# Attention after a quantised feed-forward: tile 14's rows are transposed behind the second quarter of the last product, and tile 15's rows are scaled behind the fourth exponential

## The chip, the cores and the metric

The program runs on one core of one Trainium2 chip. The metric is the time of one execution on the device in microseconds (us). The engines are named as the profile names them: PE (TensorE, with PEld for its weight loads), DVE (VectorE), ACT (ScalarE), POOL (GpSimd) and SP (SyncE, which here only issues DMAs). Each engine runs its own list of instructions strictly in order. Engines wait for each other by counting semaphores.

## The reference

Four residual steps on `x` of shape (4, 512, 512) with a context `ctx` of shape (4, 512, 128):

```
x = x + graph(ctx, layernorm(x))               # top-k similarity graph, sigmoid, symmetrised
x = x + ffn(layernorm(x))                      # 8-bit activations, ternary weights, SiLU gate,
                                               # Hadamard transform of the inner row, down product
x = x + attention(q=layernorm(x), k=ctx, v=ctx)   # 32 query heads, 8 key heads of 16, softmax
x = x + fp8_product(layernorm(x), w)           # one e4m3 scale for all of x
```

The change lies at the seam of the second and the third step. The attention takes its queries from the normalised rows that the feed-forward has just updated:

```
mean = SUM/512;  rstd = (var + 1e-5) ** -0.5
normalised row = x * rstd - mean * rstd
scores = softmax(q k^T / 4);  out = scores v
```

## The kernel before, in words

The 2048 rows of `x` are 16 tiles of 128 rows (NT = 16), four to a batch. The feed-forward runs as a software pipeline, `tile_step(i, ...)`, in which tile i is multiplied by the gate and up weights while tile i-4 gets its down product. Nothing is scheduled automatically: every engine's list is written out by hand.

After its down product, a tile k goes through a chain over five engines, so that the attention can use it:

1. DVE, `x_updated(k)` (L1486, L1489): adds the product to `x`, sums the row, writes the negated mean (`nm_ok`). The same function counts `x_ok`.
2. ACT, `squares(k)` (L588): sum of squared deviations, with a drain (`sq_ok`).
3. POOL, `spread(k)` (L1087, L1089, L1091): three tiny operations that make `RSTD` and `NBIAS` (`rs_ok`).
4. ACT, `scaled_rows(k)` (L594): the normalised rows into the buffer XN (`n_ok`). `normal(k)` is `squares(k)` and `scaled_rows(k)` one after the other.
5. PE, `normal_turned(k)` (L828): four 128x128 float32 transposes of XN into a PSUM bank (`n_ps`).
6. ACT, a copy of that bank to XNT (L634 in the pipeline, L649 for tile 14, L663 for tile 15; `nt_ok`).
7. POOL, `parts(k)` (L1099 to L1105): splits XNT into three bfloat16 parts (`q_ok`), which SP stores.

The attention is a list of 32 units (4 batches of 8 key heads) and three steps that drain it. In step u, PE interleaves three kinds of work:

- `rows(u, ..., c)` for c = 0 to 7 (L930, two matmuls each): the scores with queries in rows, whose maxima DVE takes (`row_maxima`, L1538, 128x1024 each). They make the shift of the softmax. POOL turns the shift into parts and stores them by DMA (`shift`, L1132 to L1147).
- `scores(u, ..., n)` for n = 0 to 15 (L909, one matmul each): the scores of unit u-2 with keys in rows, for which ACT takes 16 exponentials (L658). Three PSUM banks hold them, so that scores n needs the exponential of n-3 to be over.
- `values(...)` (L950): the weighted sums, from the exponentials.

The seam lies in units 0 to 2. The last two down products are done there: product(14) in unit 0, and product(15) in four quarters (L807, L809) behind `rows` c = 1 to 4 of unit 1. `x_updated(15)` stands on DVE behind the maxima c = 5 of unit 1. Unit 2 is the first that has scores and exponentials, and PE starts its scores once `x_ok` is 16. ACT loads the table of the exponential ahead of the first one (ACT_TABLE_LOAD, L658). POOL does parts(14) and spread(15) in this order in unit 1, then the shift of unit 2, then parts(15).

Of the kernel before, what the change touches and what calls it, by code (L numbers as in the profile page):

```python
# [33 lines left out]
NT = B * S // P  # L34
# [105 lines left out]
def after(i, n):  # L140

    return not isinstance(i, int) or i >= n
# [24 lines left out]
def graph_ffn_attention(nc, stack, mem, base, ps, m, x, ctx_in, wq, wk, gamma, w_gate, w_up, w_down, w_out, eye, had):  # L167
# [160 lines left out]
    def halves(u):  # L328

        few = {27: (0,), 28: (1, 2), 29: (3, 4), 30: (5, 6), 31: (7,)}.get(u, ())  # L330
        if KV + 3 <= u < 27:
            few = ((u - 3) % KV,)
        return [((u - KV - 3) // KV if u < 27 else B - 2, h // 2, h % 2) for h in few]
# [56 lines left out]
    with nc.Block() as block:  # L390
# [64 lines left out]
        def _(act):  # L455
# [129 lines left out]
            def squares(k):  # L585

                act.wait_ge(nm_ok, k + 1)
                act.activation(XN, m["X"][:, k, :], ACT.Square, bias=NMEAN[:, k:k + 1], accum_out=SQ[:, k:k + 1])  # L588
                act.drain().then_inc(sq_ok, 1)  # L589

            def scaled_rows(k):

                act.wait_ge(rs_ok, k + 1)
                act.activation(XN, m["X"][:, k, :], ACT.Identity, bias=NBIAS[:, k:k + 1], scale=RSTD[:, k:k + 1]).then_inc(n_ok, 1)  # L594

            def normal(k):

                squares(k)
                scaled_rows(k)
# [47 lines left out]
            act.wait_ge(q_ok, NT - 2)  # L647
            act.wait_ge(n_ps, NT - 1)
            act.activation(XNT, TC.rearrange("p (a b) -> p a b", a=KT), ACT.Copy).then_inc(nt_ok, 1)  # L649
            normal(NT - 1)  # L650

            def step(u, g, b, head, shift, main, quot):
                if main:
                    if after(u, 4):
                        act.wait_ge(pv_ok, 4 * (u - 3))
                    for n in range(16):
                        act.wait_ge(st_ps, 16 * (u - 2) + n + 1)
                        act.activation(PT[:, g % 2 * TB + n // G, n % G, :], ST[:, BANKS[n], :], ACT.Exp, scale=HD ** -0.5).then_inc(e_ok, 1)  # L658
                        if n == 11 and u == 2:

                            act.wait_ge(q_ok, NT - 1)
                            act.wait_ge(n_ps, NT)
                            act.activation(XNT, TC.rearrange("p (a b) -> p a b", a=KT), ACT.Copy).then_inc(nt_ok, 1)  # L663
                        if quot and n == (8 if head else 10 if u == NG else 6):
                            sums_out(u)
                    for q, t, largest in halves(u):
                        if not largest:
                            k = q * TB + t
                            act.wait_ge(nm4_ok, k + 1)
                            if k:  # L670
                                act.wait_ge(xc_used, k)
                            act.activation(XC, m["X"][:, k, :], ACT.Abs, bias=nm4[:, t:t + 1]).then_inc(xc_ok, 1)
                elif quot:
                    sums_out(u)

            def sums_out(u):
                act.wait_ge(pv_ok, 4 * (u - 2))
                if after(u, 4):
                    act.wait_ge(ot_ps, u - 3)
                act.activation(OT, OUTS(u - 3), ACT.Copy).then_inc(o_ok, 1)  # L680
            units(act, step)
            act.wait_ge(wr_ps, 1)
            act.activation(wo_raw, ps[:, 0:2, :].rearrange("p a b -> p (a b)").bitcast(BF16), ACT.Copy)

        @block.tensor
        def _(pe):
# [112 lines left out]
            def product(k, few=range(IT)):  # L799

                if 0 in few:
                    pe.wait_ge(ht_ok, 4 * (k + 1))
                    if k == 0:
                        pe.wait_ge(cs_ok, 1)
                    else:
                        pe.wait_ge(x_ok, k)
                    pe.matmul(Dn, PICK, CSUM, start=True, stop=False, skip_group_check=True)  # L807
                for q in few:
                    ins = pe.matmul(Dn, HQT[:, q, :], m["WDT"][:, q, :], start=False, stop=q == IT - 1,  # L809
                                    skip_group_check=True)  # L810
                if IT - 1 in few:
                    ins.then_inc(d_ps, 1)

            def inner_turned(k, c):
                pe.wait_ge(hq_ok, 4 * k + c + 1)
                if 4 * k + c >= 1:
                    pe.wait_ge(ht_ok, 4 * k + c)
                for q in range(4):
                    low = HQ[:, c, q * P:(q + 1) * P].bitcast(BF16).rearrange("p (f two) -> p f two", two=2)[:, :, 0]
                    ins = pe.transpose(TA.bitcast(BF16)[:, q * P:(q + 1) * P], low, m["EYEB"])  # L820
                ins.then_inc(ht_ps, 1)

            def normal_turned(k):
                pe.wait_ge(n_ok, k + 1)
                if k >= 1:
                    pe.wait_ge(nt_ok, k)
                for q in range(KT):
                    ins = pe.transpose(TC[:, q * P:(q + 1) * P], XN[:, q * P:(q + 1) * P], m["EYE"])  # L828
                ins.then_inc(n_ps, 1)
# [124 lines left out]
            def last_tiles(u, c):  # L954

                if u == 0:
                    if c == 4:
                        product(NT - 2)
                    if c >= 5:
                        inner_turned(NT - 1, c - 5)  # L960
                    if c == 7:
                        inner_turned(NT - 1, 3)
                elif 1 <= c <= 4:
                    product(NT - 1, range(4 * (c - 1), 4 * c))
                elif c == 6:
                    normal_turned(NT - 2)

            def step(u, g, b, head, shift, main, quot):
                late = lambda t: values(u - 3, (g - 3) % KV, b if g >= 3 else b - 1, t)
                for t in range(TB):  # L970
                    for j in range(G):
                        if main:
                            scores(u, g, b, G * t + j)
                        if head and j % 2 == 0 and (u or t >= 2):
                            rows(u, g, b, 2 * t + j // 2)
                            if u < 2:
                                last_tiles(u, 2 * t + j // 2)
                        if shift and t == 0 and j == 1:
                            pe.wait_ge(mx_ok, 8 * u)
                            pe.transpose(SM[use(g, 0) ^ 1][0:TB * G, 0, 0:P], MX[:, (g - 1) % 2, :, :].rearrange("p j t -> p (j t)"),  # L980
                                         m["EYE"]).then_inc(mt_ps, 1)
                        if head and quot and (t, j) in ((0, 1), (0, 3), (1, 3)):
                            late({(0, 1): 1, (0, 3): 2, (1, 3): 3}[t, j])
                        if not head:
                            drained(u, G * t + j)
                    if u == 2 and t == 1:
                        normal_turned(NT - 1)
                    if head and quot and t == 2:
                        sums_back(u)
                if head and main:  # L990
                    values(u - 2, (g - 2) % KV, b if g >= 2 else b - 1, 0)
# [831 lines left out]
```

## Time and profile before

| | |
|---|---|
| median of 3 runs | 951.35 us (950.1 to 953.25) |
| the profiled execution | 953.18 us |
| its span, first to last instruction | 951.3 us, so 1.88 us lie around it |
| DVE busy | 809.8 us, 85% of the span |
| PE busy | 789.5 us, 83% |
| ACT busy | 693.8 us, 73% |
| POOL busy | 320.8 us, 34% |
| mean granted TensorE clock | 0.921 |

The rows below come from the profiled execution alone, and its times are counted from the start of its span. A difference between two places in the trace is therefore compared with 953.18, and the median of the runs lies 1.83 us under it. The granted clock has two levels in the trace, 1.00 (2.4 GHz) and 0.50 (1.2 GHz); a value between them is a stretch that has some of both.

### The profile page before, as it was taken

How to read it: one execution, taken by the hardware profiler on the slowest of the kernel's cores; microseconds unless marked ns; L12 is line 12 of the kernel's file. 1: busy time of each engine (PE TensorE's matmuls, PEld its weight loads, DVE VectorE, ACT ScalarE, POOL GpSimd, SP SyncE). 2: the span in 40 equal slices, each digit the busy share in tenths (PEclk: the TensorE clock that was granted, in tenths of full speed). 3: DMA queues.
4: the chain of work that ended last, by engine and by line, in shares of the span. 5: the costliest groups of instructions: out<-in, count | busy, mean ns of one | idle time of the engine just before them, and what ended most of it. 6: DMA issues, size and time to landing. Idle time of an engine off the chain costs nothing. (4 is left out here: it accounts for less than half of the span.)

```text
span 951.3 us, 14035 instructions
## 1 busy us (share of the span) xinstructions
PE 789.5 (83%) x4693; PEld 384.7 (40%) x4731; DVE 809.8 (85%) x1257; ACT 693.8 (73%) x1165; POOL 320.8 (34%) x514
## 2 busy tenths in 40 slices
PE   7303077888999999998887999999999999999744
PEld 3102064555666666665632333333333333322222
DVE  5889996889999999999575888888888888999785
ACT  3869778556887887877735777777777777777765
POOL 6153300010543443343235333333343334333324
PEclk9755598989999999999887999999999999999969
DMA  8402240000011011011950322333333332000078
GB/s 312 185 1 93 84 177 0 1 1 1 1 34 34 1 35 34 1 34 35 125 75 23 55 43 43 43 43 43 44 43 44 44 43 43 2 1 2 2 220 134
DMA packets 49527, 51.90 MB, mean 55 GB/s; under 512 B 7600, under 2 KB 38320, under 8 KB 48944
## 3 DMA queue, kind: packets, MB, share of 16 engines
q1 hardware_dynamic: 44080, 46.42, 21.8%
q0 software_dynamic: 5376, 4.59, 3.2%
q8 instruction: 38, 0.62, 0.3%
q14 instruction: 33, 0.27, 0.1%
HBM read 34.34 MB, written 16.25 MB: 53 GB/s over the span
## 5 line engine op out<-in xcount | busy, mean ns | idle before, releaser
L1538 DVE TENSOR_REDUCE mem<-ps 128x2 f32<-128x1024 f32 x256 | 305.5, 1221 | 57.0 <-PE ps L930 52.9
L658 ACT ACTIVATE mem<-ps 128x512 f32<-128x512 f32 x512 | 281.1, 610 | 90.5 <-PE ps L909 87.4
L909 PE MATMUL ps<-mem 99*128 99x512 bf16 x512 | 180.5, 387 | 8.7 <-ACT mem L658 4.6
L930 PE MATMUL ps<-mem 96*128 96x512 bf16 x512 | 156.1, 386 | 4.6 <-DVE mem L1538 4.3
L950 PE MATMUL ps<-mem 128*32 128x512 f32 x1024 | 136.3, 605 | 0.0
L909 PEld LDWEIGHTS ps<-mem 99*128 99x128 bf16 x512 | 48.9, 97 | 175.2 <-ACT mem L658 115.7
L1451 DVE TENSOR_TENSOR mem<-mem 128x1024 f32<-128x1024 f32 x64 | 77.9, 1218 | 0.4
L1452 DVE TENSOR_TENSOR mem<-mem 128x1024 f32<-128x1024 f32 x64 | 77.9, 1217 | 0.0
L878 PE MATMUL ps<-mem 128*128 128x128 f32 x512 | 73.3, 287 | 3.6 <-ACT mem L609 3.6
L867 PE MATMUL ps<-mem 128*128 128x512 bf16 x253 | 67.0, 387 | 5.9 <-DVE mem L1516 5.7
L862 PE MATMUL ps<-mem 128*128 128x512 bf16 x238 | 64.1, 389 | 7.0 <-ACT mem L604 6.0
L878 PEld LDWEIGHTS ps<-mem 128*128 128x128 f32 x512 | 64.2, 196 | 5.6 <-ACT mem L609 4.9
L1160 POOL TENSOR_TENSOR mem<-mem 128x256 f32<-128x256 f32 x32 | 25.1, 786 | 121.9 <-DVE mem L1578 121.9
L930 PEld LDWEIGHTS ps<-mem 96*128 96x128 bf16 x512 | 47.4, 99 | 46.4 <-DVE mem L1538 6.3
L577 ACT ACTIVATE mem<-mem 128x512 f32<-128x512 f32 x64 | 45.2, 730 | 25.9 <-DVE mem L1479 25.9
L1516 DVE TENSOR_TENSOR mem<-mem,ps 128x512 f32<-128x512 f32 x64 | 43.9, 686 | 21.3 <-PE ps L867 12.8
L809 PE MATMUL ps<-mem 128*128 128x512 bf16 x254 | 59.5, 386 | 0.9 <-issue 0.2
L618 ACT ACTIVATE mem<-ps,mem 128x512 f32<-128x512 f32 x64 | 44.8, 700 | 16.4 <-PE ps L862 16.4
L1147 POOL DMA_DIRECT2D mem<-mem x96 | 47.9, 503 | 18.4 <-issue 18.4
L582 ACT ACTIVATE mem<-ps,mem 128x512 bf16<-128x512 int16 x64 | 44.8, 699 | 9.6 <-PE ps L820 8.2
L1087 POOL TENSOR_SCALAR mem<-mem 128x1 f32<-128x1 f32 x16 | 15.3, 957 | 103.7 <-ACTq L589 103.4
L627 ACT ACTIVATE mem<-ps 128x512 f32<-128x512 f32 x64 | 39.1, 611 | 12.1 <-PE ps L878 12.0
(245 smaller groups left out, 1338.9 us busy)
## 6 DMA issues: line engine op xcount, KB each, us to landing
mem<-q_parts SPq DMA_DIRECT2D x96, 128.0 KB, 4.3
q_parts<-mem SPq DMA_DIRECT2D x24, 256.0 KB, 2.9
mem<-in_x SPq DMA_DIRECT2D x4, 1024.0 KB, 10.7
mem<-in_L_ffn_w_gate SPq DMA_DIRECT2D x4, 1024.0 KB, 14.4
mem<-in_L_ffn_w_up SPq DMA_DIRECT2D x4, 1024.0 KB, 6.7
mem<-in_L_ffn_w_down SPq DMA_DIRECT2D x4, 1024.0 KB, 6.6
out<-mem SPq DMA_DIRECT2D x16, 256.0 KB, 3.1
out<-mem POOLq DMA_DIRECT2D x16, 256.0 KB, 3.9
```

What stands on the lines that cost most here:

```text
L658: act.activation(PT[:, g % 2 * TB + n // G, n % G, :], ST[:, BANKS[n], :], ACT.Exp, scale=HD ** -0.5).then_inc(e_ok, 1)
L809: ins = pe.matmul(Dn, HQT[:, q, :], m["WDT"][:, q, :], start=False, stop=q == IT - 1, skip_group_check=True)
L862: ins = pe.matmul(Gp, XQT[:, i % 2, k, :], m["WGT"][:, k, c * 512:(c + 1) * 512], start=k == 0, stop=k == KT - 1)
L867: ins = pe.matmul(Up, XQT[:, i % 2, k, :], m["WUT"][:, k, c * 512:(c + 1) * 512], start=k == 0, stop=k == KT - 1)
L878: ins = pe.matmul(Y[:, c % 2, q * P:(q + 1) * P], ZT[:, c % 2, q, :], m["HAD"], start=True, stop=True)
L909: pe.matmul(ST[:, BANKS[n], :], KS[0:ROWS, d, k, t * P:(t + 1) * P], QS[0:ROWS, d, G * k + j, :], start=True, stop=True).then_inc(st_ps, 1)
L930: ins = pe.matmul(SM[half(u, c)][:, h, :], QS[0:KROWS, d, G * k + 2 * (c % 2) + h, t * P:(t + 1) * P], KS[0:KROWS, d, k, :], start=True, s ...
L950: ins = pe.matmul(OUTS(w)[VW * j:VW * (j + 1), :], V[:, g // 2, t, g % 2, :], PT[:, g % 2 * TB + t, j, :], start=t == 0, stop=t == TB - 1, ...
L1147: pool.dma_start(QS[KROWS + q:KROWS + q + 1, w // 2, G * k:G * k + G, :], NM[:, k, q, :]).then_inc(sh_ok[k], 16)
L1451: v.tensor_tensor(d4[:, :, 0], s4[:, :, 0], s4[:, :, 1], ALU.add)
L1452: v.tensor_tensor(d4[:, :, 1], s4[:, :, 0], s4[:, :, 1], ALU.subtract)
L1538: v.tensor_reduce(MX[:, g % 2, 2 * (c % 2):2 * (c % 2) + 2, c // 2:c // 2 + 1], SM[half(u, c)], AX.X, ALU.max, negate=True).then_inc(mx_ok, 1)
```

## The change

Two pieces of the seam are put elsewhere in the lists of PE and ACT. No instruction is added or removed.

- PE: `normal_turned(14)` stood behind `rows` c = 6 of unit 1. It now stands behind the second quarter of product(15), that is behind `rows` c = 2.
- ACT: `scaled_rows(15)` stood right behind `squares(15)`, ahead of all exponentials. It now stands behind the fourth exponential of unit 2.

```
@@ ACT, behind the copy of tile 14's transposed rows
-            normal(NT - 1)
+            squares(NT - 1)
...
                     for n in range(16):
                         act.wait_ge(st_ps, 16 * (u - 2) + n + 1)
                         act.activation(PT[:, g % 2 * TB + n // G, n % G, :], ST[:, BANKS[n], :], ACT.Exp, scale=HD ** -0.5).then_inc(e_ok, 1)
+                        if n == 3 and u == 2:
+                            scaled_rows(NT - 1)
@@ PE, last_tiles(u, c), unit 1
                 elif 1 <= c <= 4:
                     product(NT - 1, range(4 * (c - 1), 4 * c))
-                elif c == 6:
-                    normal_turned(NT - 2)
+                    if c == 2:
+                        normal_turned(NT - 2)
```

PE's list in unit 1 before, from product(15)'s first instruction (L807) to the first scores of unit 2 (L909). L930 is `rows`, L809 the product, L828 the transposes of tile 14:

```order
L807 MATMUL ps<-mem 128x512
L809 MATMUL ps<-mem 128x512 x4
L930 MATMUL ps<-mem 128x512 x2
L809 MATMUL ps<-mem 128x512 x4
L930 MATMUL ps<-mem 128x512 x2
L809 MATMUL ps<-mem 128x512 x4
L930 MATMUL ps<-mem 128x512 x2
L809 MATMUL ps<-mem 128x512 x4
L930 MATMUL ps<-mem 128x512 x4
L828 MATMUL ps<-mem 128x128 x4
L930 MATMUL ps<-mem 128x512 x2
L909 MATMUL ps<-mem 128x512
```

The same stretch of PE's list now; the program has two more lines above it, so L830 is the transposes, L811 the product, L932 `rows` and L911 the scores:

```order
L809 MATMUL ps<-mem 128x512
L811 MATMUL ps<-mem 128x512 x4
L932 MATMUL ps<-mem 128x512 x2
L811 MATMUL ps<-mem 128x512 x4
L830 MATMUL ps<-mem 128x128 x4
L932 MATMUL ps<-mem 128x512 x2
L811 MATMUL ps<-mem 128x512 x4
L932 MATMUL ps<-mem 128x512 x2
L811 MATMUL ps<-mem 128x512 x4
L932 MATMUL ps<-mem 128x512 x6
L911 MATMUL ps<-mem 128x512
```

The four transposes have moved up by three pairs of L930 and two quarters of the product; the rest stands in the same order.

ACT's list at the end of the feed-forward before, with what each instruction waits for. L588 and L594 are the squares and the scaled rows, first of tile 14 and then of tile 15; L649 and L663 are the copies of their transposed rows:

```order
L588 ACTIVATE mem<-mem 128x512 [waits mean_negated]
L594 ACTIVATE mem<-mem 128x512 [waits rstd]
L649 ACTIVATE mem<-ps 128x512 [waits normal_transposed_ps,parts_ready]
L588 ACTIVATE mem<-mem 128x512 [waits mean_negated]
L594 ACTIVATE mem<-mem 128x512 [waits rstd]
L658 ACT_TABLE_LOAD
L658 ACTIVATE mem<-ps 128x512 [waits scores_in_psum] x12
L663 ACTIVATE mem<-ps 128x512 [waits normal_transposed_ps,parts_ready]
```

And ACT's list now, where L665 is the copy for tile 15:

```order
L588 ACTIVATE mem<-mem 128x512 [waits mean_negated]
L594 ACTIVATE mem<-mem 128x512 [waits rstd]
L649 ACTIVATE mem<-ps 128x512 [waits normal_transposed_ps,parts_ready]
L588 ACTIVATE mem<-mem 128x512 [waits mean_negated]
L658 ACT_TABLE_LOAD
L658 ACTIVATE mem<-ps 128x512 [waits scores_in_psum] x4
L594 ACTIVATE mem<-mem 128x512 [waits rstd]
L658 ACTIVATE mem<-ps 128x512 [waits scores_in_psum] x8
L665 ACTIVATE mem<-ps 128x512 [waits normal_transposed_ps,parts_ready]
```

Tile 15's L594 has gone behind four exponentials. The table load, which itself waits for nothing, follows the squares directly, and no second table load appears.

## Rows read from the trace of the kernel before

**Rows 1.** Stretch, length, busy us (count) of PE, PEld, DVE, ACT, POOL, then clock.

```profile
487.00:529.00 42.00, 34.78 (x139) 12.22 (x140) 27.54 (x30) 21.61 (x40) 19.53 (x39) 0.76 0.08 20
529.00:885.00 356.00, 348.90 (x1995) 112.36 (x1993) 315.19 (x380) 273.23 (x506) 128.22 (x279) 1.00 0.24 35
```

**Rows 2.** Waits from 486 to 530 us: total, times, longest, in us.

```profile
DVE mem L1538 <- PE ps L930: 14.5, 12, 4.6
...
ACT mem L594 <- POOL mem L1091: 6.1, 2, 4.8
```

**Rows 3.** Timeline of ACT: start, us, instruction, and idle time before it.

```profile
488.89 0.81 ACT L594 ACTIVATE mem<-mem 128x512 f32<-128x512 f32 x1 [1.36 <-POOL mem L1091]
497.95 0.60 ACT L649 ACTIVATE mem<-ps 128x512 f32<-128x512 f32 x1 [8.24 <-PE ps L828]
499.02 0.72 ACT L588 ACTIVATE mem<-mem 128x512 f32<-128x512 f32 x1 [0.48 <-DVE mem L1489]
499.65 0.19 ACT L588 ACTIVATION_READ_ACCUMULATOR mem<-mem 128x1 f32 x1
504.58 0.81 ACT L594 ACTIVATE mem<-mem 128x512 f32<-128x512 f32 x1 [4.75 <-POOL mem L1091]
505.42 1.28 ACT L658 ACT_TABLE_LOAD   x1
506.71 2.56 ACT L658 ACTIVATE mem<-ps 128x512 f32<-128x512 f32 x5
```

**Rows 4.** Timeline of POOL around parts(14) and spread(15).

```profile
498.72 0.61 POOL L1099 TENSOR_SCALAR mem<-mem 128x512 bf16<-128x512 f32 x1 [5.04 <-ACT mem L649]
...
503.11 0.19 POOL L1087 TENSOR_SCALAR mem<-mem 128x1 f32<-128x1 f32 x1 [0.20 <-issue]
...
504.36 0.19 POOL L1091 TENSOR_TENSOR mem<-mem 128x1 f32<-128x1 f32 x1
```

**Rows 5.** Timeline of PE in units 1 and 2.

```profile
493.38 0.80 PE L930 MATMUL ps<-mem 96*128 96x512 bf16 x2
...
494.89 0.60 PE L930 MATMUL ps<-mem 96*128 96x512 bf16 x2
...
497.25 0.60 PE L828 MATMUL ps<-mem 128*128 128x128 f32 x4
...
502.44 1.03 PE L930 MATMUL ps<-mem 96*128 96x512 bf16 x2 [0.33 <-DVE mem L1538]
507.36 1.09 PE L909 MATMUL ps<-mem 99*128 99x512 bf16 x2 [3.89 <-ACT mem L658]
508.25 1.06 PE L930 MATMUL ps<-mem 96*128 96x512 bf16 x2
...
511.24 1.06 PE L828 MATMUL ps<-mem 128*128 128x128 f32 x4
512.09 0.63 PE L909 MATMUL ps<-mem 99*128 99x512 bf16 x1
```

**Rows 6.** Timeline of DVE in units 1 and 2.

```profile
494.22 3.82 DVE L1538 TENSOR_REDUCE mem<-ps 128x2 f32<-128x1024 f32 x3 [1.07 <-PE ps L930]
497.96 0.74 DVE L1486 SCALAR_TENSOR_TENSOR mem<-ps,mem 128x512 f32<-128x512 f32 x1
...
498.90 3.48 DVE L1538 TENSOR_REDUCE mem<-ps 128x2 f32<-128x1024 f32 x3
...
509.35 1.23 DVE L1538 TENSOR_REDUCE mem<-ps 128x2 f32<-128x1024 f32 x1 [4.62 <-PE ps L930]
...
513.61 4.76 DVE L1538 TENSOR_REDUCE mem<-ps 128x2 f32<-128x1024 f32 x4 [1.33 <-PE ps L930]
```

**Rows 7.** Granted clock (third number from the right) in three stretches of 1 us.

```profile
493.00:494.00 1.00, 1.00 (x4) 0.36 (x3) 0.15 (x1) 0.00 (x0) 0.68 (x2) 0.60 0.05 8
500.00:501.00 1.00, 0.74 (x3) 0.23 (x3) 1.00 (x2) 0.00 (x0) 0.90 (x1) 0.81 0.00 0
514.00:515.00 1.00, 1.00 (x6) 0.42 (x4) 0.95 (x2) 0.96 (x2) 0.00 (x0) 0.86 0.00 0
```

## The prediction

> **What bounds the kernel now.** I read the stretches first, then the waits, then the timelines of one seam. From 529 to 885 us PE is busy 348.9 of 356 us at full clock, and nothing in that part is touched. In the 42 us before it PE is busy 34.8 us at a mean clock of 0.76 [rows 1]. So the seam is where time can be had, and all that follows shifts with it, because later units wait only for work of earlier units. The waits name two holes: DVE waited up to 4.6 us for `rows`, and ACT up to 4.8 us for POOL ahead of the scaled rows (L594) [rows 2].
>
> The timelines say how they hang together. ACT finishes tile 15's squares at 499.84, stands still for 4.75 us, scales the rows at 504.58, loads its table at 505.42 and starts the first exponential at 506.71 [rows 3]. What it waits for is POOL: parts(14) starts at 498.72, when the copy of tile 14 is there, and only behind it, at 503.11, does spread(15) start, which ends at 504.55 [rows 4]. PE had three banks filled with scores, waits 3.89 us for the first exponential and goes on at 507.36 with scores n = 3. DVE, which needs the `rows` queued behind that matmul, starts its next maxima at 509.35, after 4.62 us [rows 5, 6]. So ACT, behind POOL, sets the pace from 499.8 to 507.4.
>
> **The transposes of tile 14, moved up.** They need the scaled rows of tile 14, which end at 489.70 [rows 3], and their slot now comes at 493.38, where `rows` c = 3 starts today [rows 5]. So they wait for nothing. But PE has no pause there, and what follows is late by what they take. Four such transposes put the next matmul 0.85 us later at half clock (511.24 to 512.09) [rows 5], and I take half of that, 0.43, at full clock. The clock stands at 0.60 between 493 and 494, so it rises at about 493.8 [rows 7]. Two transposes then run at half and two at full clock: 0.64 us. The pair of `rows` behind them starts at 494.02 instead of 493.38, but wholly at full clock, so it takes 0.60 as the pair at 494.89 does, not 0.80 [rows 5]. It ends at 494.62 instead of 494.18: 0.44 us late. The bounds are 0.23 (all at full clock, less the 0.20) and 0.85.
>
> DVE is waiting for just that pair (its maxima start at 494.22 after 1.07 us idle), and from there it works without a hole to 502.38, through x_updated(15) and six more maxima [rows 6]. So these 0.44 us go through on DVE: the squares of tile 15 end at 500.28 and the maxima of unit 2, c = 0, end at 502.82. At 497.25, where the transposes stood, PE saves nothing that counts, as DVE is the later one there [rows 5, 6].
>
> What it buys is POOL. The transposes end at about 494.3, and ACT, idle for 8.24 us ahead of its copy [rows 3], copies in 0.60 us. Parts(14) starts at about 495.0 and takes the 4.39 us that lie between 498.72 and 503.11 [rows 4]. It ends at 499.4, before the squares of tile 15 at 500.28. Spread(15) follows those directly and ends 1.44 us later, at about 501.85 [rows 4].
>
> **The scaled rows of tile 15, moved behind the fourth exponential.** Behind the squares ACT now has the table load, which waits for nothing: 500.35 to 501.63. The first exponential starts at 501.63 instead of 506.71 and ends by 502.25. That is 5.08 us earlier, but PE cannot take all of it. In PE's list `rows` c = 1 stands ahead of scores n = 3, and it waits for the maxima c = 0: 502.44 today, 0.06 behind DVE [rows 5, 6], and 502.88 now. At half clock a pair lasts 1.06 us where one matmul lasts 0.63, so each holds PE for 0.43 us [rows 5]. Scores n = 3 then starts at 502.88 + 0.86 = 503.74 instead of 507.36: **3.6 us gained**. The wait for ACT has become a wait for DVE, which is busy itself.
>
> The scaled rows themselves cost nothing behind the fourth exponential. Scores n = 3 are there at 504.4, the exponential ends at 505.0, spread(15) ended 3 us before, and the scaling (0.81, of which 0.1 overlaps) delays the fifth exponential to about 505.7. That one ends at 506.3 and is needed by scores n = 7, which PE reaches eight half-clock slots behind n = 3, at 507.2. If that cover were gone, 0.7 us would be lost. The transposes of tile 15 follow n = 7 and find the rows ready.
>
> **The clock behind it.** The clock stands at 0.81 between 500 and 501 and at 0.86 between 514 and 515, so it fell at about 500.6 and came back at about 514.3, 3.0 us after the transposes of tile 15 started at 511.24 [rows 5, 7]. From 508.25 on PE has no pause there, and half clock sets the pace. I take it that both stay: it falls at 500.6, and it comes back at the same place of the program, 3.6 us earlier. The bounds of this: it never falls, or it comes back no earlier than today (both below).
>
> **The sum.** 953.18 - 3.6 = 949.6 for an execution such as the profiled one. The median of the runs lies 1.83 us under that execution, so I predict 951.35 - 3.6 = 947.75, **947.8 us**. With 0.23 or 0.85 for the transposes it is 947.5 or 948.2. No DMA is added or put at another place in a queue; POOL's DMAs of the shift of unit 2 follow spread(15) and can only come earlier.
>
> **The rivals.**
>
> *More: the clock stays up.* Without its gap of 3.89 us [rows 5] PE may not fall to half clock at all. Scores n = 3 would then start at 503.3, and DVE's seven maxima c = 1 to 7, 1.19 us apart as the four at 513.61 are [rows 6], would run from 503.5 to 511.8. Today they end at 518.37. That is 6.5 us, 944.8 us; with half of it, where the clock falls but returns early, 946.3. Against it: the clock fell at 500.6, before the gap began at 503.5 [rows 5, 7], and the change thins PE out just ahead of that by taking the transposes away from 497.25. Chance 0.14. The Trainium skill, page "TensorE: Matmul & The Clock Gate", section "HAM oscillation — how this bites in real kernels", says that idle gaps let the array fall back to half rate and that work kept together keeps it warm. By that rule this rival would be the likeliest case; this trace, where the fall comes ahead of the gap, does not bear it out for this place.
>
> *Less: the clock returns late.* If it comes back no earlier than 514.3, PE has 3.6 us more of half clock, some eight slots of 0.43 instead of 0.22 us, 1.7 us. Then 1.9 us are left: 949.5. The clock came back only after 6.9 us of unbroken matmuls, so a place is not sure. Or the head start is partly used up where ACT, with the same 18 operations in unit 2, is the later one. Chance 0.15.
>
> *Nothing.* The attention waits later for something that does not move with the seam. I see no such wait: the next loads of q and k are issued by the count of scores. 951.4. Chance 0.06.
>
> *Slower: PE stands behind the transposes.* PE's list is in order, so if the scaled rows of tile 14 were late, three pairs of `rows`, half of product(15), x_updated(15), and with it everything in unit 2 would stand behind the wait. It decides from 493.38 on, 3.68 us later than the rows are ready today (489.70) [rows 3]. At 3.6 us beyond that (497.0) the gain is gone; at 500.0 the kernel is 3.0 us slower, 954.4. Nothing in the chain of tile 14 is touched, so the chance is 0.04.
>
> **How the numbers follow.** The forecast has 0.61, and its own range is 946.8 to 949.0, from the bounds of the transposes and as much again for the spread of the runs. About 0.3%, 2.85 us, is what a measurement of this kernel can tell from no change, and it is not far from 3.6. I give 0.54 of the forecast's 0.61 to faster, 0.07 to no difference. With the clock rival, faster is 0.68; with the smaller gain and nothing, the same is 0.28; slower 0.04. The range, 945.6 to 949.9, leaves out the full clock rival, nothing and slower.
>
> **What the profile after would show.** The transposes of tile 14 at about 493.4 without a wait; DVE's maxima c = 3 about 0.4 us later than 494.22; parts(14) on POOL at about 495.0, and spread(15) right behind the squares of tile 15; the table load at about 500.4 and the first exponential at about 501.6; scores n = 3 at about 503.8, behind `rows` c = 1 rather than an exponential; no wait of the scaled rows; the 3.89 and 4.62 us gone; the clock back near 510.7. It is wrong if the transposes wait for ACT, if spread(15) is still late so that the fifth exponential waits for it, or if the clock's return does not move.

## The result and the profile after

| | before | changed |
|---|---|---|
| median | 951.59 us (6 runs, 950.1 to 953.6) | 945.66 us (6 runs, 944.6 to 948.97) |
| ratio | | 0.9943, 95% interval 0.9927 to 0.9960 |
| second set of runs, same program | 951.86 us (14 runs) | 947.62 us (6 runs), 0.9961 (0.9949 to 0.9973) |
| the profiled execution, its span | 953.18, 951.3 | 947.66, 945.8 |

The change made the kernel faster: by the ratios, 5.4 us in one set of runs and 3.7 us in the other (the medians differ by 5.9 and 4.2); 3.6 us (0.9962) had been forecast. Four of the first set's six runs lie between 944.6 and 945.8 us, at a mean granted clock of 0.930 to 0.932, and one of the second's (944.79, 0.932), while the other seven lie between 947.4 and 949.6, at 0.922 to 0.927.

The first set's profiled execution is 5.5 us shorter in its span than the one of the prediction. Nearly all of that lies in the seam: the 356 us behind it are the same to 0.1 us of PE's busy time. Two stretches, columns as in [rows 1]:

```profile
487.00:523.50 36.50, 32.54 (x139) 11.90 (x140) 27.26 (x29) 21.17 (x40) 19.56 (x39) 0.86 0.09 23
523.50:879.50 356.00, 348.95 (x1996) 112.41 (x1994) 315.37 (x380) 273.21 (x507) 128.12 (x278) 1.00 0.23 35
```

The seam is 5.5 us shorter for the same work (27.26 us of DVE, against 27.54 in [rows 1]), and its mean clock rose from 0.76 to 0.86. The prediction had expected 3.6 us of the first, and of the second only what comes of 3.6 us less at half clock.

The waits of the seam (total, times, longest):

```profile
DVE mem L1540 <- PE ps L932: 9.4, 12, 1.6
```

The scaled rows of tile 15 no longer wait for POOL; the 4.6 us of DVE [rows 2] are gone, and its longest wait is 1.6 us.

ACT's timeline now; L588 and L594 are still the squares and the scaled rows:

```profile
488.82 0.81 ACT L594 ACTIVATE mem<-mem 128x512 f32<-128x512 f32 x1 [1.35 <-POOL mem L1093]
493.00 0.60 ACT L649 ACTIVATE mem<-ps 128x512 f32<-128x512 f32 x1 [3.36 <-PE ps L830]
498.17 0.72 ACT L588 ACTIVATE mem<-mem 128x512 f32<-128x512 f32 x1 [4.58 <-DVE mem L1491]
...
499.07 1.28 ACT L658 ACT_TABLE_LOAD   x1
500.37 1.57 ACT L658 ACTIVATE mem<-ps 128x512 f32<-128x512 f32 x3
503.09 0.60 ACT L658 ACTIVATE mem<-ps 128x512 f32<-128x512 f32 x1 [1.15 <-PE ps L911]
503.58 0.80 ACT L594 ACTIVATE mem<-mem 128x512 f32<-128x512 f32 x1
504.29 1.59 ACT L658 ACTIVATE mem<-ps 128x512 f32<-128x512 f32 x3
```

The first exponential starts 2.20 us behind the start of the squares; before it was 7.69 [rows 3]. After three exponentials ACT waits 1.15 us for PE (L911), where PE had waited 3.89 us for ACT [rows 5]. The scaled rows start without a wait.

POOL around parts(14) and spread(15), against [rows 4]:

```profile
493.77 0.61 POOL L1101 TENSOR_SCALAR mem<-mem 128x512 bf16<-128x512 f32 x1 [0.15 <-ACT mem L649]
...
499.10 0.19 POOL L1089 TENSOR_SCALAR mem<-mem 128x1 f32<-128x1 f32 x1 [1.01 <-ACTq L589]
```

Parts(14) ends at 498.09, ahead of the squares of tile 15 (498.99). POOL stands idle for 1.01 us, and spread(15) follows the squares.

PE and DVE, against [rows 5] and [rows 6]:

```profile
492.30 0.60 PE L830 MATMUL ps<-mem 128*128 128x128 f32 x4
...
501.59 1.04 PE L932 MATMUL ps<-mem 96*128 96x512 bf16 x2 [0.64 <-DVE mem L1540]
502.42 1.06 PE L911 MATMUL ps<-mem 99*128 99x512 bf16 x2
...
506.26 1.06 PE L830 MATMUL ps<-mem 128*128 128x128 f32 x4
```

```profile
493.37 3.82 DVE L1540 TENSOR_REDUCE mem<-ps 128x2 f32<-128x1024 f32 x3 [0.51 <-PE ps L932]
497.11 0.74 DVE L1488 SCALAR_TENSOR_TENSOR mem<-ps,mem 128x512 f32<-128x512 f32 x1
...
498.05 3.48 DVE L1540 TENSOR_REDUCE mem<-ps 128x2 f32<-128x1024 f32 x3
...
502.66 1.23 DVE L1540 TENSOR_REDUCE mem<-ps 128x2 f32<-128x1024 f32 x1 [0.95 <-PE ps L932]
```

Scores n = 3 (502.42) stand right behind `rows` c = 1, which waited for DVE's maxima c = 0, over at 501.53. The hole of 4.62 us on DVE has become one of 0.95.

The granted clock, against [rows 7]:

```profile
491.00:492.00 1.00, 1.00 (x5) 0.44 (x4) 0.36 (x1) 0.00 (x0) 0.31 (x2) 0.84 0.00 0
498.00:499.00 1.00, 0.34 (x1) 0.04 (x1) 1.00 (x2) 0.81 (x2) 0.09 (x1) 1.00 0.00 0
499.00:500.00 1.00, 0.58 (x3) 0.22 (x3) 1.00 (x2) 0.93 (x1) 0.76 (x2) 1.00 0.03 8
500.00:501.00 1.00, 0.72 (x4) 0.11 (x2) 1.00 (x2) 0.99 (x3) 0.42 (x2) 1.00 0.10 25
501.00:502.00 1.00, 0.41 (x2) 0.14 (x3) 0.71 (x2) 0.94 (x2) 0.20 (x1) 0.78 0.00 0
508.00:509.00 1.00, 1.00 (x5) 0.42 (x4) 0.40 (x1) 0.56 (x2) 0.00 (x0) 0.80 0.00 0
```

It came back at about 491.3 in unit 1 (493.8 before), fell at about 501.6 and came back at about 508.4: 6.8 us of half clock behind 500 us, where there had been 13.7. Ahead of the fall PE was busy for 0.34, 0.58 and 0.72 of each microsecond. The kernel before had a thin place there too:

```profile
499.00:500.00 1.00, 0.19 (x1) 0.00 (x0) 1.00 (x1) 0.81 (x2) 0.59 (x2) 1.00 0.00 0
```

Up to scores n = 3, the places that the prediction named came 1.1 to 1.3 us ahead of their forecast times (the first exponential at 500.37 instead of 501.63, scores n = 3 at 502.42 instead of 503.74). The half clock of unit 1 was 3.4 us here, and 6.8 us in the execution that the forecast was worked out from.

### The profile page after: what moved, and what is told of

Same layout as the page of the kernel before. It is cut to its first block and busy times, and to the rows that moved or that the text cites. A ratio compares the mean times of both kernels' runs of the same rounds, so it can differ in the third digit from the quotient of the medians.

```text
span 945.8 us, 14073 instructions
## 1 busy us (share of the span) xinstructions
PE 790.9 (84%) x4731; PEld 384.1 (41%) x4731; DVE 810.0 (86%) x1257; ACT 693.4 (73%) x1165; POOL 321.1 (34%) x514
## 5 line engine op out<-in xcount | busy, mean ns | idle before, releaser
L911 PE MATMUL ps<-mem 99*128 99x512 bf16 x512 | 179.5, 385 | 4.6 <-ACT mem L658 0.6
L932 PE MATMUL ps<-mem 96*128 96x512 bf16 x512 | 155.5, 385 | 5.4 <-DVE mem L1540 5.0
L911 PEld LDWEIGHTS ps<-mem 99*128 99x128 bf16 x512 | 48.9, 97 | 170.3 <-ACT mem L658 110.8
L869 PE MATMUL ps<-mem 128*128 128x512 bf16 x256 | 67.5, 387 | 5.6 <-DVE mem L1518 5.5
L864 PE MATMUL ps<-mem 128*128 128x512 bf16 x256 | 66.8, 384 | 5.8 <-ACT mem L604 5.8
L932 PEld LDWEIGHTS ps<-mem 96*128 96x128 bf16 x512 | 47.2, 99 | 46.8 <-DVE mem L1540 7.5
L811 PE MATMUL ps<-mem 128*128 128x512 bf16 x256 | 59.2, 383 | 0.0
## 6 DMA issues: line engine op xcount, KB each, us to landing
mem<-in_x SPq DMA_DIRECT2D x4, 1024.0 KB, 10.2
```

What stands on the lines that cost most here:

```text
L864: ins = pe.matmul(Gp, XQT[:, i % 2, k, :], m["WGT"][:, k, c * 512:(c + 1) * 512], start=k == 0, stop=k == KT - 1)
L869: ins = pe.matmul(Up, XQT[:, i % 2, k, :], m["WUT"][:, k, c * 512:(c + 1) * 512], start=k == 0, stop=k == KT - 1)
L911: pe.matmul(ST[:, BANKS[n], :], KS[0:ROWS, d, k, t * P:(t + 1) * P], QS[0:ROWS, d, G * k + j, :], start=True, stop=True).then_inc(st_ps, 1)
L932: ins = pe.matmul(SM[half(u, c)][:, h, :], QS[0:KROWS, d, G * k + 2 * (c % 2) + h, t * P:(t + 1) * P], KS[0:KROWS, d, k, :], start=True, s ...
```

## The experiments

To compare executions that start the seam at different times, the table counts from the start of tile 14's squares (the L588 ahead of the L594 in [rows 3]). The stretches go to x_updated(15) on DVE; from the start of tile 15's squares to the first exponential; from the first to the 13th exponential, the first one behind the copy of tile 15; and over the whole seam, from the first squares to the 13th exponential. "Half clock" is the length of the half-clock stretch in unit 1 and of the one in unit 2, worked out from the granted clock in steps of a quarter of a microsecond. What lies behind the 13th exponential took 434.9 to 435.5 us in all twelve profiles. What lies ahead of the seam varied more: tile 14's squares started between 485.3 and 488.8 us, although only the last kernel tried ("filled in unit 1 too") has anything new ahead of them. So up to 3.5 us between two executions do not come from the seam, and the ratios, from 5 to 12 runs each, carry that.

| kernel | ratio (95%) | to x_updated(15) | squares(15) to 1st exp | 1st to 13th exp | seam | half clock |
|---|---|---|---|---|---|---|
| before | | 11.23 | 7.69 | 9.36 | 29.34 | 6.8, 13.7 |
| before, second profile | | 10.01 | 7.70 | 8.87 | 27.64 | 3.4, 10.2 |
| changed | 0.9943 (0.9927 to 0.9960) | 10.44 | 2.20 | 10.37 | 24.07 | 3.4, 6.8 |
| changed, second profile | 0.9961 (0.9949 to 0.9973) | 10.44 | 2.19 | 8.73 | 22.42 | 3.4, 3.4 |
| scaled rows only | 0.9947 (0.9931 to 0.9962) | 11.20 | 2.19 | 9.48 | 23.93 | 6.8, 6.8 |
| transposes only | 0.9976 (0.9966 to 0.9987) | 11.79 | 4.32 | 9.26 | 26.42 | 6.8, 10.2 |
| table early | 0.9954 (0.9940 to 0.9968) | 10.45 | 0.92 | 11.64 | 24.06 | 3.4, 6.8 |
| transposes behind c = 5 | 0.9935 (0.9919 to 0.9951) | 9.88 | 2.19 | 8.73 | 21.86 | 3.4, 3.4 |
| filled | 0.9941 (0.9928 to 0.9954) | 10.45 | 2.19 | 7.58 | 21.28 | 3.4, none |
| filled, c = 5 | 0.9935 (0.9917 to 0.9953) | 10.00 | 2.20 | 7.76 | 21.02 | 3.4, none |
| filled more | 0.9907 (0.9892 to 0.9922) | 8.55 | 2.19 | 8.20 | 20.00 | none, none |
| filled before | 0.9981 (0.9970 to 0.9992) | 11.31 | 7.70 | 6.44 | 26.51 | 6.8, none |

**The changed kernel again.** No edit.

> The changed kernel once more, unchanged, for a second profiled execution. If the extra gain over the forecast (about 5.4 us for the ratio against 3.6) is a matter of where the half clock of the seam happens to lie in an execution, the time of the seam before the first scores (498.0 us in the first profile after, 498.8 before) should come out different again, by up to 1 us, with the clock rising at another place. If the gain is in the program itself, the first scores start at 498.0 us again. Ratio to before 0.994, between 0.9927 and 0.996, either way.

The first scores do not start elsewhere relative to the seam: x_updated(15) is 10.44 us behind the squares in both. What differs is the clock of unit 2. Here it comes back just ahead of 504 us, after 3.4 us:

```profile
500.00:501.00 1.00, 0.55 (x2) 0.27 (x3) 0.57 (x2) 0.80 (x2) 0.34 (x1) 0.75 0.00 0
503.00:504.00 1.00, 1.00 (x4) 0.41 (x3) 0.80 (x1) 1.00 (x3) 0.44 (x2) 0.54 0.00 0
504.00:505.00 1.00, 1.00 (x9) 0.71 (x7) 0.93 (x2) 0.99 (x3) 1.00 (x3) 1.00 0.02 4
```

DVE's last six maxima of unit 2, from 503.20 on, follow each other without a hole, and the 13th exponential comes 1.64 us sooner behind the first. So the expectation was wrong on the place and right that executions differ. The two profiled executions of the change differ by 2.87 us: 1.14 ahead of the seam, 1.65 in it. The ratio lies at the forecast. Neither profiled execution stands for the median of its set (944.79 us against 947.62, and 947.66 against 945.66).

**The kernel before again.** No edit.

> The kernel before once more, for a second profiled execution. If the pace of the seam depends on where the clock falls and returns in an execution, the stretch from the squares of tile 14 to the 13th exponential (29.3 us in the first profile) comes out different by 0.8 to 2 us; if it is fixed by the program, it is 29.3 us within 0.1.

It is 1.70 us shorter than in the first profile. 1.22 us of this come from unit 1, where the clock was back after 3.4 us instead of 6.8, and 0.49 from unit 2. The wait is the same to 0.01 us:

```profile
498.01 0.72 ACT L588 ACTIVATE mem<-mem 128x512 f32<-128x512 f32 x1 [0.48 <-DVE mem L1489]
...
503.59 0.81 ACT L594 ACTIVATE mem<-mem 128x512 f32<-128x512 f32 x1 [4.76 <-POOL mem L1091]
```

Against this profile the change took 3.57 us off the seam in its first profile and 5.22 in its second; against the profile of the prediction, 5.27 and 6.92. The pair with the same half clock in unit 1 (3.4 us) is this profile and the change's first. In it the forecast's terms can be read one by one: 0.43 us lost up to x_updated(15) (forecast 0.44), 5.50 gained from there to the first exponential (5.52), 1.50 given back up to the 13th (1.48). In unit 2 the clock came back 1.85 us behind the start of tile 15's transposes here (512.09 against 510.24) and 2.13 in the change.

**The scaled rows only.**

```
-                    if c == 2:
-                        normal_turned(NT - 2)
+                elif c == 6:
+                    normal_turned(NT - 2)
```

> Only the scaled rows of tile 15 are moved behind the fourth exponential; the transposes of tile 14 stay behind rows c = 6. Theory: with parts(14) late, spread(15) ends at about 504.5 us, just when the fourth exponential is over, so the scaled rows wait 0 to 0.5 us there and the first exponential still starts right behind the table load; scores n = 3 start at about 503, and the ratio is that of the whole change within 0.1%, 0.994. The 0.4 us that the transposes cost ahead of product(15) would come back. Rival: the transposes carry the gain, since POOL's order makes spread(15) late; then the fifth exponential waits 2 us or more and the ratio is 0.998 or above.

Spread(15) ends at 504.84, and the fourth exponential at 504.83:

```profile
504.65 0.19 POOL L1093 TENSOR_TENSOR mem<-mem 128x1 f32<-128x1 f32 x1
```

```profile
501.50 1.57 ACT L658 ACTIVATE mem<-ps 128x512 f32<-128x512 f32 x3
504.23 0.60 ACT L658 ACTIVATE mem<-ps 128x512 f32<-128x512 f32 x1 [1.15 <-PE ps L911]
504.88 0.81 ACT L594 ACTIVATE mem<-mem 128x512 f32<-128x512 f32 x1
505.60 1.55 ACT L658 ACTIVATE mem<-ps 128x512 f32<-128x512 f32 x3
```

The scaled rows start 0.05 us behind the exponential. The seam is 23.93 us and the ratio 0.9947. So this piece alone gives the gain of the whole change, as far as the intervals can tell, and the rival (the fifth exponential waits 2 us or more, 0.998) is out.

**The transposes only.**

```
-                elif c == 6:
-                    normal_turned(NT - 2)
+                    if c == 2:
+                        normal_turned(NT - 2)
```

> Only the transposes of tile 14 are moved up; the scaled rows of tile 15 stay ahead of the exponentials. Theory: spread(15) ends 1.4 us behind the squares, the scaled rows take 0.8 us, and the first exponential starts about 2.2 us later than with the whole change, at 502.5 us; PE reaches scores n = 3 at about 503.2 instead of 502.4. So it keeps most of the gain: ratio 0.995, 0.7 us above the whole change. Rival: the move of the scaled rows carries the gain, and this one gives under 1 us (ratio 0.999 or above).

The first exponential comes 4.32 us behind the squares, 2.1 us more than with the whole change, where about 2.2 were expected:

```profile
498.74 0.72 ACT L588 ACTIVATE mem<-mem 128x512 f32<-128x512 f32 x1 [4.57 <-DVE mem L1489]
...
500.94 0.81 ACT L594 ACTIVATE mem<-mem 128x512 f32<-128x512 f32 x1 [1.38 <-POOL mem L1091]
501.77 1.28 ACT L658 ACT_TABLE_LOAD   x1
503.06 2.56 ACT L658 ACTIVATE mem<-ps 128x512 f32<-128x512 f32 x5
```

But the gain, 2.3 us (0.9976), is less than the 4.8 (0.995) expected, and more than the rival's. Scores n = 3 start 6.03 us behind x_updated(15), 0.72 later than with the whole change (5.31), about the 0.8 that were expected. In its profile the transposes cost 0.48 to 0.59 us ahead of x_updated(15) (11.79 against 11.20 to 11.31 of the three kernels without them there that also had 6.8 us of half clock), and the half clock of unit 2 lasted 10.2 us. How much of the missing gain is the clock's is not settled by one profile.

**The table early.**

```
+            act.activation(m["GAM"][:, 1:2], m["GAM"][:, 0:1], ACT.Exp)
             squares(NT - 1)
```

The added line is an exponential of one number a row, whose result nobody reads; ACT loads the table for it.

> The whole change, and an exponential of one element a row into a column that nobody reads any more, ahead of the squares of tile 15, so that the table is loaded there, where ACT waits for DVE. Theory that the maxima c = 0 of unit 2 on DVE and not the first exponential release scores n = 3: the first exponential starts 1.3 us earlier behind the squares, scores n = 3 stay where they are, and the ratio is that of the whole change, 0.995, within 0.1%. Rival that the exponentials are on the path: 1.3 us gained, ratio 0.9935.

The first exponential starts 0.92 us behind the squares instead of 2.20, and the 13th stays where it is: the seam is 24.06 us, against 24.07 in the profile of the change with the same half clock. ACT now waits for PE instead:

```profile
495.75 1.28 ACT L650 ACT_TABLE_LOAD   x1
...
501.22 0.60 ACT L659 ACTIVATE mem<-ps 128x512 f32<-128x512 f32 x1
502.39 1.32 ACT L659 ACTIVATE mem<-ps 128x512 f32<-128x512 f32 x2 [0.58 <-PE ps L912]
505.22 0.60 ACT L659 ACTIVATE mem<-ps 128x512 f32<-128x512 f32 x1 [1.50 <-PE ps L912]
```

Scores n = 3 start 5.30 us behind x_updated(15), against 5.31. So DVE's maxima, and not the exponentials, release them. (Its ratio, 0.9954, lies between the change's two.)

**The kernel before, with PE's hole filled.**

```
+            def filler(n):
+                pe.wait_ge(nt_ok, NT - 1)
+                for q in range(n):
+                    pe.transpose(TC[:, q % 4 * P:(q % 4 + 1) * P], m["EYE"], m["EYE"])
...
                             rows(u, g, b, 2 * t + j // 2)
+                            if u == 2 and 2 * t + j // 2 == 1:
+                                filler(36)
```

The other places are 8 behind scores n = 0 and 4 behind scores n = 2.

> The kernel before, with additional transposes of the identity in the hole of PE (8 behind scores n = 0, 4 behind scores n = 2, 36 behind rows c = 1), so that the wait for the first exponential stays and PE is busy in it. Theory that wait and half clock are two costs: the first exponential stays 7.7 us behind the squares, the clock stays at 1.00 behind it, and the stretch from the first to the 13th exponential goes from 9.4 to about 7.6 us: 1.5 to 2 us gained, ratio 0.998. Rival that the half clock costs nothing of its own: ratio 1.000.

The wait stays (7.70 us), the clock stays at 1.00 from 498 to 515 us, and the 13th exponential comes 6.44 us behind the first instead of 9.36 or 8.87. The columns are those of [rows 1]:

```profile
498.00:515.00 17.00, 15.46 (x95) 8.49 (x94) 11.32 (x11) 11.49 (x22) 9.91 (x18) 1.00 0.01 2
```

The ratio is the expected 0.998. So without half clock this stretch is 2.4 to 2.9 us shorter, though the wait is still there, in the one profile; the ratio of the runs gives 1.8 us (0.8 to 2.9).

**The change with filled holes.** 4 transposes of the identity behind `rows` c = 6, 4 behind c = 7, 8 behind scores n = 0, 4 behind n = 2, in the same way.

> The whole change, and 20 additional transposes of the identity into the free bank of tile 14's transposed rows, which nobody reads, at places of units 1 and 2 where PE waits for DVE (4 behind rows c = 6, 4 behind c = 7, 8 behind scores n = 0, 4 behind scores n = 2). Theory that the half clock of about 7 us behind 501.4 us costs 2.0 to 2.6 us, and that PE's thin work ahead of it brings it: the clock stays at 1.00 there, the maxima c = 1 to 7 follow each other at 1.2 us, and the ratio to before is 0.9915 to 0.992. Rival that DVE and ACT set the pace there anyway: the clock stays up and the time is that of the whole change, or 0.5 us longer by the work added. Third: the clock falls all the same and the time does not change.

The clock stays up, and DVE, which had holes of up to 1.3 us, now takes its last seven maxima of unit 2 in one piece:

```profile
503.86 8.19 DVE L1552 TENSOR_REDUCE mem<-ps 128x2 f32<-128x1024 f32 x7 [0.52 <-PE ps L932]
```

The seam is 1.1 us shorter than in the change's better profile and 2.8 us than in its other. The ratio, 0.9941, is short of the expected 0.992. Against the same runs of the kernel before, the change itself stood at 0.9961, and not at the 0.9943 of its first set. Beyond that the fill gained 0.0020, 1.9 us, which lies between the 1.1 and 2.8 of the profiles; but the two intervals overlap.

**The transposes behind c = 5.** There PE has just issued the pair that DVE needs, and waits for DVE itself.

```
-                    if c == 2:
-                        normal_turned(NT - 2)
+                elif c == 5:
+                    normal_turned(NT - 2)
```

> The whole change with the transposes of tile 14 behind rows c = 5 instead of c = 2, nothing added. Theory that the 0.43 to 0.56 us which they cost ahead of c = 3 is all that their place matters: x_updated(15) starts 10.0 or 11.2 us behind the squares of tile 14, as in the two profiles of before, the first exponential 2.2 us behind the squares of tile 15, the scaled rows wait for nothing, and the ratio is 0.9947, 0.05% under that of the whole change, which a measurement can hardly tell. Rival that their early place also helps POOL's later work: ratio 0.996 or above.

x_updated(15) starts 9.88 us behind the squares, against 10.44, with 3.4 us of half clock in both. DVE's chain there:

```profile
493.00 5.12 DVE L1540 TENSOR_REDUCE mem<-ps 128x2 f32<-128x1024 f32 x4 [1.41 <-PE ps L932]
498.04 0.74 DVE L1488 SCALAR_TENSOR_TENSOR mem<-ps,mem 128x512 f32<-128x512 f32 x1
```

The four maxima c = 2 to 5 follow each other without the 0.51 us hole that stands in the change ahead of c = 3. The ratio, 0.9935, was expected at 0.9947; its interval overlaps both of the change's.

**Both together.** The transposes behind c = 5, and the fill without the 4 behind c = 6.

> The scaled rows of tile 15 behind the fourth exponential, the transposes of tile 14 behind rows c = 5 instead of c = 2, and 16 of the additional transposes (4 behind rows c = 7, 8 behind scores n = 0, 4 behind scores n = 2). Theory: behind c = 5 PE waits for DVE, so the 0.55 us that the transposes cost ahead of c = 3 do not arise, parts(14) still ends before the squares of tile 15, and the clock stays up behind 500 us: the stretch from the squares of tile 14 to the 13th exponential is 20.7 us, 0.5 under the filled kernel, and the ratio to before 0.9935. Rival: half clock from 487 to 494 lasts longer in this one and PE is the later one anyway; then it is that of the filled kernel, 0.994.

Ratio as expected, 0.9935; the seam 21.02 us instead of 20.7. The 16 additional transposes took 0.84 us off the seam of the kernel without them (21.86), but the ratio of that one was 0.9935 too, so the runs don't show it.

**Filled in unit 1 too.** 20 more transposes of the identity: 2 behind `rows` c = 6 and 8 around c = 7 of unit 0, 10 in unit 1, behind PE's transposes of the maxima of unit 0. With the 16 of the kernel before this one that makes 36. It has the lowest ratio of all.

```
+                    if c == 6:
+                        filler(2, NT - 2)
                     if c == 7:
+                        filler(6, NT - 2)
                         inner_turned(NT - 1, 3)
+                        filler(2, NT - 2)
...
+                        if u == 1 and t == 0 and j == 1:
+                            filler(10, NT - 2)
```

> The kernel with the transposes of tile 14 behind rows c = 5 and 16 additional transposes, and 20 more of them where PE waits around the start of unit 1 (10 in unit 0 behind c = 6 and c = 7, 10 behind the transposed maxima of unit 0). Theory that thin work on PE also brings the half clock of 3.4 or 6.8 us that starts around 487 us, and that PE sets the pace through product(15): the clock stays at 1.00 there too, x_updated(15) starts 8 to 9 us behind the squares of tile 14 instead of 10.0, and the ratio to before is 0.992. Rival that DVE's chain of maxima sets the pace there: the clock stays up, but x_updated(15) stays at 10 us and the ratio at 0.9935.

The clock is 1.00 over the whole seam:

```profile
487.00:510.00 23.00, 20.50 (x111) 10.41 (x110) 20.00 (x22) 13.94 (x27) 13.28 (x28) 1.00 0.03 8
```

x_updated(15) comes 8.55 us behind the squares, and the ratio is 0.9907 (five runs), where 0.992 was expected, the upper end of the interval. Its median is 943.97 us against 951.76 for the kernel before beside it. Against the same runs, the kernel with the transposes behind c = 5 and nothing added had 0.9935, and in the profiles its seam was 1.86 us longer.

## Why the prediction was right, point by point

- **ACT behind POOL sets the pace: right.** With the scaled rows moved and nothing else, the gain is there (0.9947, seam 23.93 us).
- **The transposes cost 0.44 us ahead of c = 3: right in size, partly by chance.** 10.44 us against 9.88 to 10.01 with the short half clock, 11.79 against 11.20 to 11.31 with the long one: 0.43 to 0.56, and 0.48 to 0.59. The forecast had two of the four at half clock, 0.64 us, less 0.20 for a pair of `rows` that then runs at full clock. In the change's first profile the clock was back at 491.3, so all four ran at full clock (492.30 to 492.74), and nothing came off for the pair, which ran at full clock (0.60 us) in the second profile of the kernel before as well. The forecast's bound for four transposes at full clock, 0.23, was therefore too low.
- **What they buy is POOL, in time for the fifth exponential: right in the mechanism, but it was not needed.** Without them spread(15) ends 0.01 us behind the fourth exponential, and the scaled rows lose 0.05 us. The prediction had given spread(15) 3 us of slack and had not asked what happens without the transposes.
- **The first exponential 5.08 us earlier, and only 3.6 taken by PE: right.** From x_updated(15) to the first exponential it took 8.75 us before and 3.26 now, 5.49 less; forecast 5.52 less. To scores n = 3 it took 9.40 before and 5.31 now, 4.09 less; forecast 4.06, from which the 0.44 of the transposes go off. The table load ahead of the squares showed that the rest waits for DVE.
- **The scaled rows cost nothing among the exponentials: right** in these profiles; no wait is left, and the fifth exponential follows at once. Where the clock stayed up, in the filled kernel, PE did wait 0.17 us for the fifth exponential ahead of scores n = 7.
- **The clock comes back at the same place of the program: wrong.** It is not a matter of the program alone. The kernel before had its clock back 3.0 us behind the start of tile 15's transposes in one profile and 1.85 in the other. In the first profile after it was back 2.1 us behind that start (508.4 against 506.26), in the second 0.6 us ahead of it (503.92 against 504.52). Half clock in unit 2 lasted 6.8 and 3.4 us; from 500.6 to 510.7, as forecast, would have been 10.1. In unit 1 it lasted 3.4 us instead of 6.8, which the kernel before also had in its second profile, so the change is not the cause of that one. Of the 5.5 us of the first profile, 0.85 came up to x_updated(15), where 0.44 had been expected as a loss; 5.49 at the wait; 1.01 were given back between the first and the 13th exponential, where the forecast had 1.48; and 0.17 lie behind.
- **The rival "the clock stays up": its first case did not come, its second did.** The clock fell in both profiles after, as the forecast said. But the rival also priced a clock that "falls but returns early", at 946.3 us, that is with half of what its full price of 944.8 adds to the forecast. That is what both profiles show (6.8 and 3.4 us of half clock instead of 10.1), and the first set's 945.66 lies nearer to 946.3 than to the forecast's 947.8. With the fill the clock stays, and the seam of the change falls by 1.1 to 2.8 us. The Trainium skill, page "TensorE: Matmul & The Clock Gate", section "HAM oscillation — how this bites in real kernels", says that work kept together keeps the array at full rate. The traces of the four filled kernels agree: 1.00 from 493 us to the end of the seam. Closing the one long gap was not enough here: with it closed, the clock still fell, behind 3 us in which PE was busy for 0.34, 0.58 and 0.72 of each. In all eight profiles without additional transposes it fell in both units.
- **The table load.** It puts off the first exponential by its 1.28 us and nothing besides: loaded earlier, the first exponential comes 2.20 - 0.92 = 1.28 us sooner behind the squares. The Trainium skill, page "ScalarE: Activation LUTs", section "What ACT_TABLE_LOAD costs", gives about 2.66 us for a switch, with a drain of 1.38 us in it. Here the measurement decides: that drain does not show between the load and the exponential, which follow each other within 0.02 us.

So the wait, its release and what DVE left of the gain were as forecast, term by term, where the half clock of unit 1 is the same on both sides (3.57 us against 3.6). That the size came out near 3.6 in the second set of runs is in part luck: the forecast had taken the clock from one execution of the kernel before, and of the two that were profiled that is the one with more half clock. The first set's 945.66 lies below the forecast's own 946.8 to 949.0 and only 0.06 us inside the whole range of 945.6 to 949.9. How much of each single run is the clock's, in the seam and ahead of it, stays open, since only one execution of each set is profiled.

## What to carry to other kernels

When an engine stands in front of a long list for one late scalar, move the instruction that needs it behind the work that doesn't, and then ask which engine is the later one: here exponentials that came 5.5 us earlier moved the next scores by only 4.1, because DVE was next. A second piece that was moved to feed the first can turn out to be unneeded, or to cost its own length where it stands ahead of the pair that the later engine waits for; try each alone. Look for thin stretches on PE as well as for waits: the half clock behind one took 2.4 to 2.9 us of the seam of the kernel before, and additional transposes in PE's holes took the ratio from 0.9935 (0.9919 to 0.9951) to 0.9907 (0.9892 to 0.9922). And compare stage by stage: whole executions differed by up to 3.5 us ahead of the seam.

## What was not expected of the hardware

The clock's half-rate stretches differ between executions of the same program: in unit 1 they lasted 6.8 us in one profile of the kernel before and 3.4 in the other, in unit 2 13.7 and 10.2; the changed kernel had 6.8 and 3.4 in unit 2. One such difference moved the seam by 0.5 to 1.6 us. Ahead of the seam there was another, between 450 and 463 us: 6.8 and 10.2 us in the two profiles of the kernel before, 10.2 and 3.4 in those of the change, and none in two kernels ("transposes only", "filled before"). These two started the seam at 485.9 and 485.3 us, two of the three earliest of the twelve. With 36 additional transposes no half-rate stretch was left in the seam.
